# A recurrent kernel on eight cores: no pad column in a chunk's rows, B and C merged with the step matmuls, four DRAM copies of the rows

## What was changed

The pad column is gone: a slot holds only the four sequences, the scan of a step writes its slot from the first element, and the hidden state is found at the third place of each triple. A chunk of four steps has 16 rows. The bias of the step sizes comes as a [128, 96] tile with zeros where B and C go; ScalarE copies it into the PSUM bank ahead of each chunk, and all eight projection matmuls accumulate onto it. The weights of B and C are loaded behind those of the step sizes, so that the matmul of the first row group is 96 wide and gives both. The six small matmuls go. The store writes a chunk's rows to four places in DRAM, and each read back takes copy i for partitions 32i to 32i+31. `mean_ones` is loaded at step 13 instead of with the first small loads; the weight loads stand at other steps; the matmuls that TensorE does before its inputs have come are other ones (108 of 64 columns ahead of the biases, one of 128, none behind); the third `input_gates` is after step 5 instead of 6, and the mean of the weight is taken at step 20 instead of 19. The read back of the second last chunk's C also waits for one read of the chunk two before it.

```diff
-SLOT = 3 * (UNITS + Q)
-ROW = BL + 1
+SLOT = 3 * UNITS
+ROW = BL
+COPIES = 4
...
-        bc_rows = nc.dram_tensor("bc_rows", (len(CHUNKS), 2 * N * ROW * LMAX), F32).ap()
+        bc_rows = nc.dram_tensor("bc_rows", (COPIES, len(CHUNKS), 2 * N * ROW * LMAX), F32).ap()
...
-        LOADS_S = ((cols, "cols"), (b_step, "b_step"), (w_deltaT, "w_deltaT"), (w_bc, "w_bc"), (w_dt, "w_dt"), (a_log, "a_log"),
-                   (mean_ones, "mean_ones"))
+        LOADS_S = ((cols, "cols"), (step_bias, "step_bias"), (w_deltaT, "w_deltaT"), (w_dt, "w_dt"), (w_step[:, :, D:], "w_bc"), (a_log, "a_log"))
...
-        INPUT_GATES = {0: 1, 1: 2, 6: 3}
-        MEAN_WEIGHT, TAKE_MEAN = 19, 19
+        INPUT_GATES = {0: 1, 1: 2, 5: 3}
+        MEAN_WEIGHT, TAKE_MEAN = 20, 20
+        MEAN_ONES = 13
...
-                sp.dma_start(bc_rows[k, 0:2 * n].rearrange("(r c) -> r c", r=2 * N), low_of(k)).then_inc(rows_stored, 16)
+                sp.dma_start(bc_rows[:, k, 0:2 * n].rearrange("i (r c) -> r i c", r=2 * N), low_of(k).unsqueeze(1).broadcast_to([2 * N, COPIES, n // N])).then_inc(rows_stored, 16)
...
-                sp.dma_start(bc_all[:, k % 3, 0:n], bc_rows[k:k + 1, 0:n].broadcast_to([P, n])).then_inc(b_spread[k], 16)
+                sp.dma_start(bc_all[:, k % 3, 0:n], bc_rows[:, k, 0:n].unsqueeze(1).broadcast_to([COPIES, P // COPIES, n])).then_inc(b_spread[k], 16)
...
-                sp.dma_start(bc_all[:, k % 3, n:2 * n], bc_rows[k:k + 1, n:2 * n].broadcast_to([P, n])).then_inc(c_spread[k], 16)
+                if k == SECOND:
+                    sp.wait_ge(read_ready[k - 2], nth(k - 2, Q, 1))
+                sp.dma_start(bc_all[:, k % 3, n:2 * n], bc_rows[:, k, n:2 * n].unsqueeze(1).broadcast_to([COPIES, P // COPIES, n])).then_inc(c_spread[k], 16)
...
-            w1_steps, emb_steps, qkv_steps = (1, 2, 3, 6, 7, 10, 11, 13), (14, 15, 18, 19), (22, 23, 26, 27, 29, 30)
+            w1_steps, emb_steps, qkv_steps = (2, 4, 5, 6, 8, 9, 10, 12), (14, 16, 17, 18), (20, 21, 22, 24, 25, 26)
             for s in range(1, T):
                 sp.wait_ge(h_ready, s)
+                if s == MEAN_ONES:
+                    load(((mean_ones, "mean_ones"),), loaded_w[3])
...
-                else:
-                    pe.wait_ge(vT_ready[k - 1], nth(k - 1, 1, 1))
-                pe.wait_ge(h_ready, CHUNKS[k][1])
+                pe.wait_ge(stepbias_ready, k + 1)
+                if k == LAST:
+                    pe.wait_ge(h_ready, CHUNKS[k][1])
                 m = ROW * size(k)
                 for q in range(Q):
-                    pe.matmul(banks[0:m, STEP_BANK, BC_AT:BC_AT + 2 * N], hidden(k, q), w_bc[:, q, :], start=(q == 0), stop=(q == Q - 1),
-                              skip_group_check=True)
-                for j in range(4):
-                    pe.matmul(banks[32 * j:32 * j + m, STEP_BANK, 0:GATE], ones[0:2, 0:m], b_step[:, j * GATE:(j + 1) * GATE],
-                              start=True, stop=False, skip_group_check=True)
-                for q in range(Q):
-                    by_row = w_step[:, q].rearrange("p (c j i) -> p j c i", c=Q, j=4)
                     for j in range(4):
-                        mm = pe.matmul(banks[32 * j:32 * j + m, STEP_BANK, 0:GATE].rearrange("p (c i) -> p c i", c=Q), hidden(k, q), by_row[:, j],
+                        n = GATE if j else GATE + 2 * N
+                        mm = pe.matmul(banks[32 * j:32 * j + m, STEP_BANK, 0:n], hidden(k, q), w_step[:, q, (3 - j) * GATE:(3 - j) * GATE + n],
                                        start=False, stop=(q == Q - 1), skip_group_check=True)
...
             for _ in range(count):
-                    pe.matmul(banks[:, bank, 2 * GATE:2 * GATE + width * P], idle_b[:, 0:P], idle_b[:, 0:P].unsqueeze(1).broadcast_to([P, width, P]),
-                              start=alone, stop=alone, skip_group_check=True)
+                    pe.matmul(banks[0:32, bank, 0:width], idle_b[:, 0:32], idle_b[:, 0:width], start=True, stop=True)
+                pe.matmul(banks[:, bank, 0:P], idle_b[:, 0:P], idle_b[:, 0:P], start=True, stop=True)
...
             pe.wait_ge(idle_ready, 1)
-            pe.wait_ge(gate_zero, 1)
-            unread(STEP_BANK, 10, True, 2)
-            for _ in range(26):
-                pe.matmul(banks[0:32, STEP_BANK, 2 * GATE:2 * GATE + 32], idle_b[:, 0:32], idle_b[:, 0:32], start=True, stop=True)
+            unread(STEP_BANK, 108, GATE)
             gate_biases()
-            unread(STEP_BANK, 7, True, 3)
...
+            def set_step_bias():
+
+                act.activation(banks[:, STEP_BANK, 0:Q * 32 + 2 * N], step_bias[:], ACT.Copy).then_inc(stepbias_ready, 1)
+
             for s in range(T):
                 gates(s)
+                if s in TAKE_STEPS:
+                    act.wait_ge(vT_ready[TAKE_STEPS[s]], nth(TAKE_STEPS[s], 1, 1))
+                    set_step_bias()
```

More of the change, by code:

```diff
@@ L95, in build @@
         biases = sb("biases", [2, 4, 4 * GATE])
-        b_step = sb("b_step", [2, 4 * GATE])
+        step_bias = sb("step_bias", [P, Q * 32 + 2 * N])
         ident = sb("ident", [P, P + PADS])
@@ L99, in build @@
         w_deltaT = sb("w_deltaT", [R, D])
-        w_step = sb("w_step", [P, Q, D])
-        w_bc = sb("w_bc", [P, Q, 2 * N])
+        w_step = sb("w_step", [P, Q, D + 2 * N])
         w_dt = sb("w_dt", [P, D])
@@ L224, in build @@
         h_ready, again_ready = sem("h_ready"), sem("again_ready")
-        wstep_psum, wstep_ready = sem("wstep_psum"), sem("wstep_ready")
+        wstep_psum, wstep_ready, stepbias_ready = sem("wstep_psum"), sem("wstep_ready"), sem("stepbias_ready")
         vT_ready = sems("vT_ready")
@@ L251, in build @@
         den_ready, inv_ready, p_ready, pT_ready = sem("den_ready"), sem("inv_ready"), sem("p_ready"), sem("pT_ready")
-        oT_second = sem("oT_second")
         pv_psum, oT_ready, zo_psum = sem("pv_psum"), sem("oT_ready"), sem("zo_psum")
@@ L268, in hidden @@
         def hidden(k, q):
-            return units[:, (CHUNKS[k][0] + 1) * SLOT + 3 * q:(CHUNKS[k][1] + 1) * SLOT:3 * Q]
+            return units[:, (CHUNKS[k][0] + 1) * SLOT + 3 * q + 2:(CHUNKS[k][1] + 1) * SLOT:3 * Q]
         def hidden_all(k):
             t0, t1 = CHUNKS[k]
-            slots = units[:, (t0 + 1) * SLOT:(t1 + 1) * SLOT].rearrange("p (t m) -> p m t", m=SLOT)[:, 0:3 * UNITS:3]
+            slots = units[:, (t0 + 1) * SLOT:(t1 + 1) * SLOT].rearrange("p (t m) -> p m t", m=SLOT)[:, 2::3]
             return slots.rearrange("p (b q) t -> p q b t", q=Q)
         def h_of(t, q):
-            return units[:, t * SLOT + 3 * q:t * SLOT + 3 * UNITS:3 * Q]
+            return units[:, t * SLOT + 3 * q + 2:(t + 1) * SLOT:3 * Q]
         def slot(t):
-            return units[:, t * SLOT:t * SLOT + 3 * UNITS]
+            return units[:, t * SLOT:(t + 1) * SLOT]
         def blend(first):
@@ L554, in preset_r @@
                 if s == 0:
-                    pe.wait_ge(gate_zero, 7)
+                    pe.wait_ge(gate_zero, 5)
                 else:
@@ L659, in keep_clock, with unread @@
                     pe.matmul(banks[:, bank], ident_b[:], w1i[:, 0, 0:HALF], start=True, stop=True)
-            def unread(bank, count, alone, width):
+            def unread(bank, count, width):
                 for _ in range(count):
-                    pe.matmul(banks[:, bank, 2 * GATE:2 * GATE + width * P], idle_b[:, 0:P], idle_b[:, 0:P].unsqueeze(1).broadcast_to([P, width, P]),
-                              start=alone, stop=alone, skip_group_check=True)
+                    pe.matmul(banks[0:32, bank, 0:width], idle_b[:, 0:32], idle_b[:, 0:width], start=True, stop=True)
+                pe.matmul(banks[:, bank, 0:P], idle_b[:, 0:P], idle_b[:, 0:P], start=True, stop=True)
             pe.wait_ge(idle_ready, 1)
-            pe.wait_ge(gate_zero, 1)
-            unread(STEP_BANK, 10, True, 2)
-            for _ in range(26):
-                pe.matmul(banks[0:32, STEP_BANK, 2 * GATE:2 * GATE + 32], idle_b[:, 0:32], idle_b[:, 0:32], start=True, stop=True)
+            unread(STEP_BANK, 108, GATE)
             gate_biases()
-            unread(STEP_BANK, 7, True, 3)
             input_gates(0)
@@ L779, in _ @@
             for q in range(Q):
-                pe.wait_ge((oT_ready, oT_second)[q], 1)
+                pe.wait_ge((oT_ready, pT_ready)[q], (1, Q + 1)[q])
                 for half in range(2):
@@ L825, in gates @@
                     act.wait_ge(h_ready, s)
-                    act.activation(slot(s)[:, 2::3], slot(s)[:, 0::3], ACT.Copy).then_inc(again_ready, 1)
+                    act.activation(slot(s)[:, 0::3], slot(s)[:, 2::3], ACT.Copy).then_inc(again_ready, 1)
                 act.wait_ge(z_psum, s + 1)
@@ L866, in weight_sum @@
                 w, part = i // 4, i % 4
-                act.wait_ge(loaded_w[i], 32)
+                act.wait_ge(loaded_w[i], 48 if i == 3 else 32)
                 own = (h_tanh, h_act)[part // 2][:, part % 2 * HALF:(part % 2 + 1) * HALF]
@@ L905, in _ @@
```

(22 more changed lines are left out.)

## The program it belongs to

```python
def cell(h, x):                                  # _L0_cond_ref, scanned over 32 steps
    i_r, i_z, i_n = jnp.split(x @ W_ih + b_ih, 3, axis=-1)
    h_r, h_z, h_n = jnp.split(h @ W_hh + b_hh, 3, axis=-1)
    r, z = jax.nn.sigmoid(i_r + h_r), jax.nn.sigmoid(i_z + h_z)
    n = jnp.tanh(i_n + r * h_n)
    h_new = (1.0 - z) * n + z * h
...
    A = -jnp.exp(A_log)                          # _L0_attn_ref, x is the GRU's output
    delta = _softplus_thresh(x @ W_delta @ W_dt + b_dt)
    Bp = x @ W_B
    Cp = x @ W_C
    abar = jnp.exp(delta[..., None] * A)
    bbar = delta[..., None] * Bp[:, :, None, :] * x[..., None]
    _, h = jax.lax.associative_scan(combine, (abar, bbar), axis=1)
    y = jnp.einsum('bldn,bln->bld', h, Cp) + x * D
...
    x = x + _L0_attn_ref(_L0_cond_ref(cond_2048, x, ...), ...)
    x = x + _L0_ffn_ref(_L0_cond2_ref(x, cond_2048[:, None, :], ...), ...)
```

## Baseline

| | us |
|---|---|
| time, median of 3 runs | 143.42 (142.79 to 145.06) |
| time of the profiled execution | 143.65 |
| its span on the slowest core (core 0) | 141.9 |
| spans of the eight cores | 134.4 to 141.9 |
| TensorE matmul busy | 117.9 (83%) |
| VectorE busy | 90.3 (64%) |
| ScalarE busy | 65.9 (46%) |
| GpSimd busy | 63.5 (45%) |
| chain that ended last: TensorE, VectorE | 42%, 23% of the span |
| mean granted TensorE clock, cores 0 to 7 | 0.880, 0.899, 0.949, 0.924, 0.924, 0.903, 0.937, 0.883 |

### Profiler output for the unedited kernel

How to read it: one execution, slowest core, us unless ns; L and a number is a source line. 1 busy time by engine, 2 the same in 40 slices (tenths; PEclk the granted TensorE clock), 3 DMA queues, 4 the chain that set the end, 5 groups by cost and what they waited for, 6 DMA issues and landing times.

```text
span 141.9 us, 6531 instructions; the slowest of 8 cores (134.4 to 141.9 us)
## 1 busy us (share of the span) xinstructions
PE 117.9 (83%) x2703; PEld 79.6 (56%) x2707; DVE 90.3 (64%) x292; ACT 65.9 (46%) x262; POOL 63.5 (45%) x124
## 2 busy tenths in 40 slices
PE   6789789979999874999989999784798797947772
PEld 4336456647877652888667676662474564713230
DVE  1214615565566872566479888687998339479991
ACT  3003433733544650445274476665562476218750
POOL 6000020061357386046728979869787201810220
PEclk9999999997558996555599999998569999999999
DMA  2762510431320491041032152241789960000001
GB/s 64 234 208 55 133 46 7 52 99 36 79 60 6 59 103 48 14 125 39 6 87 61 31 128 48 71 105 7 43 263 263 145 228 5 5 2 2 0 0 37
DMA packets 9494, 10.65 MB, mean 75 GB/s; under 512 B 1908, under 2 KB 8566, under 8 KB 9464
## 3 DMA queue, kind: packets, MB, share of 16 engines
q1 hardware_dynamic: 9464, 10.23, 31.4%
HBM read 10.08 MB, written 0.15 MB: 72 GB/s over the span
## 4 chain that ended last, share of the span: by engine, by line
PE 42%; DVE 23%; issue 10%; DMA 8%; ACT 7%; SPq 4%; POOL 4%; DVEq 0%; POOLq 0%; ACTq 0%
PE banks L579 15%; PE banks L544 7%; PE banks L537 5%; DMA w_hh<-in_w_hh 5%; SPq L440 4%; DVE state L1070 3%; DMA mean_ones<-in_mean_ones 3%; PE banks L609 3%; DVE units L1013 2%; DVE rn L1003 2%; DVE n_pre L1006 2%; ACT n_tanh L830 2%; PE banks L659 2%; PE banks L601 2%; PE banks L604 1%
## 5 line engine op out<-in xcount | busy, mean ns | idle before, releaser
L579 PE MATMUL banks<-w_hh,units 128*4 128x64 f32 x1536 | 32.7, 241 | 3.4 <-DVE units L1020 2.7
L579 PEld LDWEIGHTS banks<-w_hh,units 128*4 128x4 f32 x1536 | 25.7, 96 | 11.0 <-DVE units L1020 7.0
L822 ACT ACTIVATE r_tanh<-banks 128x64 f32<-128x64 f32 x32 | 7.1, 223 | 37.1 <-PE banks L579 37.1
L544 PE MATMUL banks<-gi,ident 128*128 128x64 f32 (+1 forms) x108 | 22.6, 346 | 0.2 <-ACT r_tanh L822 0.2
L433 POOL TENSOR_TENSOR read<-state,bc_all 128x256 f32<-128x256 f32 (+1 forms) x16 | 13.2, 827 | 20.6 <-DVE state L1070 20.6
L544 PEld LDWEIGHTS banks<-gi,ident 128*128 128x128 f32 x108 | 17.9, 232 | 4.2 <-issue 1.7
L659 PE MATMUL banks<-w1i,ident_b 128*128 128x512 bf16 x58 | 15.0, 389 | 3.7 <-DVE h_pre L1261 1.2
L1003 DVE SCALAR_TENSOR_TENSOR rn<-r_tanh,banks 128x64 f32<-128x64 f32 x32 | 7.0, 219 | 17.1 <-ACT r_tanh L822 10.5
L400 POOL TENSOR_TENSOR rate<-soft,a_pos 128x512 f32<-128x512 f32 (+1 forms) x7 | 8.9, 1275 | 14.3 <-DVE soft L1056 14.3
L537 PE MATMUL banks<-gi,ident 32*4 32x64 f32 (+1 forms) x336 | 12.1, 246 | 1.6 <-issue 1.1
L416 POOL TENSOR_TENSOR fed<-du,bc_all 128x256 f32<-128x256 f32 (+1 forms) x16 | 12.9, 822 | 0.4 <-DMA bc_all<-bc_rows 0.3
(11 more groups left out here) (176 smaller groups left out, 190.4 us busy)
## 6 DMA issues: line engine op xcount, KB each, us to landing
w_raw<-in_w SPq DMA_DIRECT2D x16, 128.0 KB, 4.6
bc_all<-bc_rows SPq DMA_DIRECT2D x12, 160.0 KB, 3.5
w_ih<-in_w_ih SPq DMA_DIRECT2D x1, 768.0 KB, 6.0
w_hh<-in_w_hh SPq DMA_DIRECT2D x3, 256.0 KB, 6.3
w_qkv<-in_w_qkv SPq DMA_DIRECT2D x6, 128.0 KB, 2.6
w_emb<-in_w_emb SPq DMA_DIRECT2D x4, 128.0 KB, 3.9
b_all<-in_b SPq DMA_DIRECT2D x1, 512.0 KB, 7.2
ln_g_all<-in_ln_g SPq DMA_DIRECT2D x1, 512.0 KB, 5.8
```

What stands on the lines that cost most here:

```text
L544: return pe.matmul(banks[:, bank, 0:c1 - c0], ident[:, t0:t0 + P], gi[:, s // GROUP, c0:c1], start=True, stop=False, skip_group_check=True)
L579: mm = pe.matmul(banks[32 * j:32 * j + BL, bank, 0:GATE], h_of(s, q), w_hh[:, gate, q, j], start=False, stop=(q == Q - 1), skip_group_chec ...
```

## On the chip

The kernel now needs 7.9% less time.

The changed kernel took 131.92 us (131.25 to 132.04) beside 144.24 us (142.79 to 146.59) of the kernel before. The ratio is 0.921, with a 95% interval of 0.915 to 0.927. The times of the kernel before scatter more than those after, and which of its cores have the lowest mean clock differs from run to run.

What follows compares the result with a forecast made beforehand. The prediction took the ring of a GRU step to bound the kernel, with TensorE ending last at chunk ends. 143.4 - 3.0 (small matmuls) - 0.8 (`mean_ones` load) gave about 139.6 us, range 136.6 to 143.4 us.

Steps and rivals of the forecast that it cites:

- the four copies "touch little": Reads of B and C rows from DRAM: GpSimd's one wait in the tail is 0.28 us, so nothing was counted.
- a way in which the change could end slower: Idle time before input gates and thinner chunk ends: two more half-clock stretches, 8.4 us, about 148 us; chance 0.08.
- The small matmuls: Nine chunk ends: B, C and bias matmuls go, about 3.7 us, taken as 3.0 as other work fills part.
- ScalarE's bias copies: Bias copies for each chunk's projection: they go into ScalarE's idle time and cost nothing.
- The load of `mean_ones`: TensorE's 1.61 us wait ahead of the step weights' product: moving the load away brings 0.8 us back.

## Afterwards

### Why the prediction was wrong

The prediction was faster, 139.6 us with a range of 136.6 to 143.4 us; it took 131.92 us. The direction was right, and the time lay 4.7 us below the range.

**The main cause.** About half of the gain comes from rows of B and C being stored in four places in DRAM and read from there. With one copy put back the changed kernel took 138.7 us, 6.8 us more. The other half is the six small matmuls that are gone from each chunk end: with six such matmuls put back it took 137.1 us, 5.2 us more. With both put back it took 144.6 us (139.6 to 146.9), as much as the kernel before within the scatter (142.9 us beside it). The medians add up, 6.8 + 5.2 = 12.0 us of 12.3 us; by the ratios to the kernel before it is 5.0 and 5.1 of 11.3 us. The matmuls cost their own time, and besides that both parts bear on one thing: with either undone, TensorE stands still where its next instructions come late, and in the changed kernel it does not: stops of over 0.7 us from 19 to 82 us number 14 on the eight cores of the kernel before, 6 with one copy, 6 with the matmuls back, and none in the changed kernel. All of them lie at places of the program about 254 matmuls and weight loads apart, or a multiple of it, and end 1.2 to 1.7 us after a 16 KB packet of TensorE's instructions has arrived.

**The step that failed: the four copies "touch little".** I put the four DRAM copies of the rows at nothing: I priced them by the one wait for rows of B that the profile named, 0.28 us of GpSimd. They were worth 6.8 us (5.0 us by the ratios), and not at that wait. 128 partitions that read one place in DRAM kept the DMA engines up to 0.9 busy at about 90 GB/s, 3 us for 256 KB; four places gave up to 297 GB/s. TensorE's instructions take a share of the same 16 DMA engines (1.1% in the changed kernel). With one copy, a core of the changed kernel moved no block of instructions from 28.0 to 31.2 us; TensorE stood still for 3.75 us between two products of one step, and over the next 6 us its mean clock was 0.63 of full speed. That the number of places read counts is shown by two more runs. With four places read in turn by neighbouring partitions, so that the read is as wide as with one copy, the kernel took 132.9 us; with rows stored in four places but all reads from the first it took 135.9 us (133.3 to 137.0). That the slow reads are what makes the block late is argued and not isolated by a run. It can't be simply that the engines were taken: on that core they were at 3.4% from 26 to 28 us and at 27.1% from 28.0 to 31.2 us, with reads issued and hardly moving. In the kernel before the engines were at 85% or more in the 4.5 us without a block ahead of its stop of 2.57 us. What the block waits for stays open. In the kernel before the four copies alone gave 2.8 us with nearly as many stops (12).

The Trainium skill, page "Runtime: NRT & Kernel Launch", section "Instruction fetch mechanics", says that an engine's instructions are refilled in blocks of 16 KiB over a DMA queue, at a cost that is mostly hidden. The trace agrees on the blocks (21 packets, 0.34 MB on TensorE's queue) and differs on the hiding: a stop of 2.57 us lay open on the chain of the kernel before, and one of 3.75 us on a TensorE with one copy.

**The clock was weighed on one side only.** I read that a stretch at half clock loses 4.2 us in 13 us, and used it only to price a way in which the change could end slower. A stretch at half clock that was already there was also something to win: from 26 to 80 us the slowest core of the kernel before was granted 0.75 and passed 1290 matmuls; that core of the changed kernel was granted 1.00 and passed 1576. The two falls of the kernel before came with or right behind TensorE standing still for 1.12 and 2.57 us under "issue", that is with nothing to wait for that the profile shows. I forecast no gain from such falls, and the change removes the stops that stood before them. After the change no core fell below 1.00 in that stretch. The clock is not all of it: the seven other cores of the kernel before were granted 0.97 to 1.00 in that stretch, though three of them fell to 0.50 to 0.60 behind it, and their recurrences took 75.8 to 81.3 us against 69.9 to 70.8 us after.

The Trainium skill, page "TensorE: Matmul & The Clock Gate", section "Part 1: The HAM clock gate", says that idle time puts TensorE's clock to 1.2 GHz and activity brings 2.4 GHz back. The falls behind the stalls agree with it.

**The small matmuls: their own time was right, what follows from it was missing.** I took 3.0 us for nine chunk ends, for the B and C matmuls and the bias matmuls that go. On a core that kept its clock, six matmuls more at each chunk end cost 3.4 us, a stop of 0.9 us in it, close to the forecast. On a core that stood still and lost its clock they cost 6.6 us, and the kernel's time is that of the slowest core: 5.2 us. ScalarE's bias copies, which I had put at nothing, take 0.24 us each. No wait of TensorE's matmuls is put down to them on the slowest core; no run isolates them.

**The load of `mean_ones`: 0.8 us expected from moving it away, nothing seen.** The wait of 1.61 us for it ahead of the step weights stood on only two of eight cores. After the change five cores wait for up to 1.39 us for `a_log`, the load that is last now. The slowest core has no wait there, but it starts its recurrence 2.4 us later than the slowest core before.

**What did not matter.** With the steps of the weight loads put back the changed kernel took 132.7 us, 0.75 us more, which is not clear of noise; the new steps in the kernel before gave nothing (145.1 against 143.7 us).

### What to carry to other kernels

Idle time of TensorE under "issue" of a microsecond or so in straight code was a late block of instructions each time here. Look for the packet of the instruction queue that ends just before TensorE goes on, look at what the DMA engines were moving, and count the clock that is lost behind it, on the slowest of all cores. A broadcast read of a small DRAM buffer by all partitions can be dear for other transfers even if nobody waits for its data; try spreading it over several places. Price a part of a change by what it frees for others too, and not by its own wait alone.

### What the runs showed of the hardware that I had not expected

- 256 KB read by 128 partitions from one place in DRAM moved at about 90 GB/s on average with up to 0.9 of the DMA engines busy; from four places it reached 297 GB/s, again with up to 0.9 busy.
- A read whose outermost dimension is 4 keeps to about 0.2 of the 16 engines, at about 90 GB/s. The Trainium skill, page "DMA: Bandwidth & Descriptors", section "Why a DMA increments its semaphore by 16 and not by 1", says that the outermost dimension bounds how many engines a DMA uses; the trace agrees (share 0.2 to 0.3 with 4, up to 0.9 with 32 or 128). Here the kernel with the narrow read was 0.95 us shorter than with the wide one from four places, which the intervals don't tell from nothing.
- TensorE goes on 1.2 to 1.7 us after the packet with its next instructions has ended (78 stops), and a packet holds about 254 matmuls and weight loads (5330 in 21 packets).
- Two parts of a change may each be worth more with the other: by the medians the copies gave 2.8 us in the kernel before and 6.8 us in the changed one. The intervals leave this open, and why they would differ was not tried.
